# A hybrid block on eight cores: one ScalarE table set in the first stage, k's transposes right behind q's projection, and a second attention without turned weights

### What does this kernel compute?

```python
x = x + attn_a(layernorm(x))     # decayed linear attention, 16 heads of 16
x = x + ffn(layernorm(x))        # 4-bit weights with scales, low-rank additions, relu
x = x + attn_b(layernorm(x))     # random-feature attention, below
x = x + ffn(layernorm(x))

# attn_a: per block of tokens, slopes give the decays
scores = einsum(q, k) * exp(-slope * (i - j))  where i >= j
out = scores @ v + (q * q_decay) @ S

# attn_b
q = q * cos + rotate_half(q) * sin          # k likewise; rotate_half(x) = (-x2, x1)
def softmax_kernel(x, R):
    x = x / max(sqrt(sum(x * x)), 1e-6)
    p = x @ R.T                             # 8 features a head
    return concat([sin(p), cos(p)]) / sqrt(16)
```

### What was edited?

ScalarE loads one table set at the start that has both the logarithm and the exponential; the inverse deviation becomes exp(-0.5 * ln(variance + eps)) on ScalarE, and VectorE's reciprocal goes. The same holds for the inverse norm of the second attention. The table of constants comes in two loads, the masks later than the rest. In the first stage the order of the weights' parts changes: k's projection begins with the first half of the weights, q's projection follows without a dequantisation step between, k's transposes come right behind it, and one dequantisation step stands behind v's projection. The expansion of the selection table moves from GpSimd to VectorE, and GpSimd masks six query heads where it masked four. In the second attention the sine product takes the plain projection, and its rotation lies in a second random matrix, `r_turned`, whose rows are turned and signed; the weights `wb` shrink from 7 to 4 blocks of 128 columns. The features are sums of two matmuls in PSUM (cosine part with `r_block`, sine part with `r_turned`), and GpSimd adds no parts. All squares come ahead of all features. Some matmuls are added that only keep TensorE running.

```diff
             sp.dma_start(qkv_f[:, 0, :], wqkv[:, 0, :]).then_inc(s["qkv_in0"], 16)
+            sp.dma_start(vec[:], cols).then_inc(s["vec_in"], 16)
...
             sp.dma_start(lora_f, lora).then_inc(s["lora_in"], 16)
-            sp.dma_start(vec[:], cols).then_inc(s["vec_in"], 16)
             sp.dma_start(up_f[:].bitcast(I32), up_q).then_inc(s["up_in"], 16)
+            sp.dma_start(cst[:, C_CAUSAL:C_DELTA], table[:, C_CAUSAL:C_DELTA]).then_inc(s["masks_in"], 16)
...
             sp.wait_ge(s["qkv_lo"], 6)
-            sp.dma_start(wb_f[:], wb).then_inc(s["wb_in"], 16)
+            sp.dma_start(wb_f, wb).then_inc(s["wb_in"], 16)
...
                 pool.tensor_tensor(qkv_lo[:, kt, c0:c1], qkv_f[:, kt, c0:c1], low(qkv_hi[:, kt, c0:c1]), ALU.subtract).then_inc(s["qkv_lo"], 1)
+            pool.wait_ge(s["xn0"], SLOTS)
             qkv_low(0, D, 2 * D)
+            qkv_low(1, D, 2 * D)
             qkv_low(0, 0, D)
-            qkv_low(1, D, 2 * D)
             qkv_low(1, 0, D)
-            for kt in range(KT):
-                qkv_low(kt, 2 * D, 3 * D)
-            pool.wait_ge(s["table_in"], 16)
-            pool.tensor_scalar(sel_r[:], cst[:, C_SEL:C_ALL].unsqueeze(2).broadcast_to([P, 2 * SEL_TILES + ONES, QB]), 1.0, 0.0,
-                               ALU.mult, ALU.add).then_inc(s["sel_r"], 1)
-            pool.wait_ge(s["sel_r"], 1)
+            qkv_low(0, 2 * D, 3 * D)
+            pool.wait_ge(s["lora_lo"], 2)
+            qkv_low(1, 2 * D, 3 * D)
...
                                    ALU.mult).then_inc(s["decay_ready"], 1)
+            pool.wait_ge(s["masks_in"], 16)
...
             pool.wait_ge(s["qT_ready"], 2)
-            pool.tensor_tensor(q_heads[:, 1, 0:4, :], qT[:, 1, :].unsqueeze(1).broadcast_to([P, 4, NQ]),
-                               head_mask[:, 0:4].unsqueeze(2).broadcast_to([P, 4, NQ]), ALU.mult).then_inc(s["mask_pool"], 1)
+            for h0, h1 in ((0, 4), (4, POOL_HEADS)):
+                pool.tensor_tensor(q_heads[:, 1, h0:h1, :], qT[:, 1, :].unsqueeze(1).broadcast_to([P, h1 - h0, NQ]),
+                                   head_mask[:, h0:h1].unsqueeze(2).broadcast_to([P, h1 - h0, NQ]), ALU.mult).then_inc(s["mask_pool"], 1)
...
                 act.wait_ge(s["variances"], TILES_NORMALISED[nth])
-                act.activation(rs_t[:, t0:t1], mv[:, t0:t1, 1], ACT.Sqrt, bias=eps[:]).then_inc(s["sd_ready"], 1)
-            def load_table(nth, function):
-                act.activation(table_test[:, nth:nth + 1], eps[:], function)
-            act.dma_start(cst[:, C_IDENT:C_DELTA], table[:, C_IDENT:C_DELTA]).then_inc(s["ident_in"], 16)
+                act.activation(rs_t[:, t0:t1], mv[:, t0:t1, 1], ACT.Ln, bias=eps[:]).then_inc(s["var_log"], 1)
+                act.wait_ge(s["var_log"], nth + 1)
+                act.activation(rs_y[:, t0:t1], rs_t[:, t0:t1], ACT.Exp, scale=-0.5).then_inc(s["sd_ready"], 1)
+            def load_table(name):
+                act.preload_act_table_set(name)
+            act.dma_start(cst[:, C_IDENT:C_CAUSAL], table[:, C_IDENT:C_CAUSAL]).then_inc(s["ident_in"], 16)
             act.wait_ge(s["eps_set"], 1)
-            load_table(0, ACT.Sqrt)
+            load_table("natural_log_exp_and_others")
...
             act.activation(qkv_hi[:, 0, :], qkv_f[:, 0, :], ACT.Copy).then_inc(s["qkv_hi"], 1)
-            act.wait_ge(s["qkv_in1"], 16)
-            act.activation(qkv_hi[:, 1, :], qkv_f[:, 1, :], ACT.Copy).then_inc(s["qkv_hi"], 1)
...
                 act.activation(xT_hi[:, :, half * 2 * P:(half + 1) * 2 * P], features(T[half]), ACT.Copy).then_inc(s["hi0"], 1)
-            act.wait_ge(s["lora_in"], 16)
-            act.activation(lora_r, lora_f, ACT.Copy).then_inc(s["lora_hi"], 1)
-            load_table(1, ACT.Exp)
+                if half == 0:
+                    act.wait_ge(s["qkv_in1"], 16)
+                    act.activation(qkv_hi[:, 1, :], qkv_f[:, 1, :], ACT.Copy).then_inc(s["qkv_hi"], 1)
...
             act.mul(nslope_col[:], vec[:, V_SLOPE_COL:V_SLOPE_COL + KT], -1.0).then_inc(s["slopes_neg"], 1)
+            act.wait_ge(s["table_in"], 16)
+            act.activation(k_decay[:], vec[:, V_SLOPE:V_SLOPE + H], ACT.Exp, scale=cst[:, C_AGE:C_AGE + 1])
+            act.activation(blk_decay[:], vec[:, V_SLOPE_COL:V_SLOPE_COL + KT], ACT.Exp, scale=-float(P)).then_inc(s["exps_small"], 1)
+            act.wait_ge(s["slopes_neg"], 2)
+            def decays(h0, h1):
+                for h in range(h0, h1):
+                    ins = act.activation(decay[:, h, :], cst[:, C_DELTA:C_DELTA + P], ACT.Exp, scale=nslope[:, h:h + 1])
+                return ins
+            decays(0, 3)
+            act.wait_ge(s["lora_in"], 16)
+            act.activation(lora_r, lora_f, ACT.Copy).then_inc(s["lora_hi"], 1)
...
                 act.activation(kT[:, m, :], M[m][:, :], ACT.Identity, bias=vec[:, V_BQK + KT + m:V_BQK + KT + m + 1]).then_inc(s["kT_ready"], 1)
-            act.wait_ge(s["table_in"], 16)
-            act.wait_ge(s["slopes_neg"], 2)
-            def decays(hq):
-                for h in range(hq * HG, (hq + 1) * HG):
-                    ins = act.activation(decay[:, h, :], cst[:, C_DELTA:C_DELTA + P], ACT.Exp, scale=nslope[:, h:h + 1])
-                ins.then_inc(s["exps"], 1)
-            act.activation(k_decay[:], vec[:, V_SLOPE:V_SLOPE + H], ACT.Exp, scale=cst[:, C_AGE:C_AGE + 1])
-            act.activation(blk_decay[:], vec[:, V_SLOPE_COL:V_SLOPE_COL + KT], ACT.Exp, scale=-float(P)).then_inc(s["exps_small"], 1)
-            decays(0)
+            decays(3, HG).then_inc(s["exps"], 1)
...
                 act.activation(q_heads[:, 0, hh, :], qT[:, 0, :], ACT.Copy, scale=head_mask[:, hh:hh + 1]).then_inc(s["mask_act"], 1)
+            decays(HG, H).then_inc(s["exps"], 1)
+            act.wait_ge(s["masks_in"], 16)
...
             ins.then_inc(s["exps_small"], 1)
-            decays(1)
-            for hh in range(4, HG):
+            for hh in range(POOL_HEADS, HG):
...
             act.wait_ge(s["norm_sq"], 1)
-            act.activation(rs_y[:, 0:48], rs_t[:, 0:48], ACT.Sqrt).then_inc(s["norm_root"], 1)
-            load_table(3, ACT.Sin)
+            act.activation(rs_y[:, 0:48], rs_t[:, 0:48], ACT.Ln).then_inc(s["norm_log"], 1)
+            act.wait_ge(s["norm_log"], 1)
+            act.activation(rs_y[:, 0:48], rs_y[:, 0:48], ACT.Exp, scale=-0.5).then_inc(s["norm_root"], 1)
+            load_table("trig_and_small")
...
             squared_sines(3)
+            load_table("natural_log_exp_and_others")
...
                 dve.wait_ge(s["sd_ready"], nth + 1)
-                ln.done(dve.reciprocal(rs_y[:, cols_], rs_t[:, cols_]))
...
             first_statistics(2)
-            root_reciprocal(0, 1)
             first_statistics(3)
+            dve.wait_ge(s["sd_ready"], 1)
...
             normalise("0", [None, xin[:, 1, :]], range(1, 2))
-            root_reciprocal(2, 2)
+            dve.wait_ge(s["sd_ready"], 2)
...
                 split_lo("0", half + 1, slice(half * 2 * P, (half + 1) * 2 * P), features(T[half]))
+            dve.wait_ge(s["table_in"], 16)
+            dve.tensor_scalar(sel_r[:], cst[:, C_SEL:C_ALL].unsqueeze(2).broadcast_to([P, 2 * SEL_TILES + ONES, QB]), 1.0, 0.0,
+                              ALU.mult, ALU.add).then_inc(s["sel_r"], 1)
...
                                   row[:, W_BV:W_BV + D].rearrange("p (a b d) -> p a b d", b=2, d=HD), ALU.add).then_inc(s["v_ready"], 1)
+            part(1)
...
             def rotated_sin(f):
-                dve.scalar_tensor_tensor(out=q_sin[:, f, :], in0=QK[f][:, OWN:2 * OWN], scalar=vec[:, V_BROT + f:V_BROT + f + 1],
+                dve.scalar_tensor_tensor(out=q_sin[:, f, :], in0=QK[f][:, 0:OWN], scalar=vec[:, V_BQ + f:V_BQ + f + 1],
...
                 rotated_sin(f)
-            rotated_cos(2)
...
             dve.tensor_scalar(u, T[1][:, 0:48], NORM_MIN * NORM_MIN, None, ALU.max).then_inc(s["norm_sq"], 1)
+            rotated_cos(2)
...
             dve.wait_ge(s["norm_root"], 1)
-            nm.done(dve.reciprocal(y, y))
...
             keep_busy(O[0], WARM_START, v_pad[:, 0].rearrange("p h c -> p (h c)"))
+            keep_busy(O[0], 1, v_pad[:, 0, 0:HG].rearrange("p h c -> p (h c)"))
...
             transposes("0", T[0], (0, 1), 0)
+            keep_busy(O[0], 1)
...
                 cols_ = slice(half * 2 * P, (half + 1) * 2 * P)
-                for w in (qkv_hi, qkv_lo):
-                    if half == 0 and w is qkv_lo:
-                        pe.wait_ge(s["qkv_lo"], 3)
+                for kt in range(KT):
+                    if half == 0 and kt == 1:
+                        keep_busy(O[0], 2)
+                    pe.wait_ge(s["qkv_hi"], kt + 1)
                     for m in range(KT):
-                        for kt in range(KT):
-                            pe.matmul(M[m][:, cols_], w[:, kt, (KT + m) * P:(KT + m + 1) * P], xT_hi[:, kt, cols_],
-                                      start=half == 0 and kt == 0 and w is qkv_hi, stop=False)
```

(120 more changed lines are left out.)

1 line of the change is left out of this document (removed).

### Where does the old version spend its time?

One profiled execution on the slowest core, in us unless ns is written; L12 is line 12 of the kernel. 1 busy time (PEld: TensorE's weight loads), 2 busy tenths in 40 slices (PEclk: granted clock), 3 DMA queues, 4 the chain that ended last, 5 costly groups with the idle time before them and its releaser, 6 DMA issues.

```text
span 115.2 us, 2165 instructions; the slowest of 8 cores (113.4 to 115.2 us)
## 1 busy us (share of the span) xinstructions
PE 102.9 (89%) x844; PEld 86.3 (75%) x844; DVE 77.9 (68%) x184; ACT 55.3 (48%) x121; POOL 44.9 (39%) x42
## 2 busy tenths in 40 slices
PE   0943599999988999999999999999989999999990
PEld 0311598797334757579999999999979879799990
DVE  0493456787999979894669764469999956734211
ACT  5130699999980480484430432365944534232200
POOL 7005780691782999225996400610074000000000
PEclk9997559999999999999999999999999999999999
DMA  3999999991000020000000010000000000000011
GB/s 83 204 274 278 329 263 268 309 323 56 9 0 0 0 91 6 0 0 6 0 0 0 16 30 6 0 0 0 0 9 0 0 0 6 0 0 0 0 46 46
DMA packets 2761, 7.64 MB, mean 66 GB/s; under 512 B 448, under 2 KB 1088, under 8 KB 2496
## 3 DMA queue, kind: packets, MB, share of 16 engines
q1 hardware_dynamic: 2608, 7.45, 22.2%
q10 hardware_dynamic: 144, 0.07, 0.3%
HBM read 7.12 MB, written 0.26 MB: 64 GB/s over the span
## 4 chain that ended last, share of the span: by engine, by line
PE 69%; DVE 15%; DMA 8%; issue 2%; ACT 2%; SPq 1%; DVEq 0%
PE bank L1038 9%; PE bank L1040 9%; PE bank L1039 9%; DMA wb_f<-wqkv 8%; PE bank L1382 6%; PE bank L1194 4%; PE bank L1149 3%; DVE attending L275 3%; PE bank L1078 3%; PE bank L1053 3%; DVE v_pad L302 2%; PE bank L1209 2%; PE bank L1073 2%; PE bank L1265 2%; PE bank L1342 2%
## 5 line engine op out<-in xcount | busy, mean ns | idle before, releaser
L1194 PE MATMUL bank<-q_heads,kT 128*128 128x512 f32 x24 | 12.1, 605 | 0.8 <-DVE attending L275 0.8
L1038 PE MATMUL bank<-dn_hi,h_hi 128*128 128x256 f32 x40 | 11.5, 288 | 0.0
L598 ACT ACTIVATE h_hi<-bank 128x512 fp32r<-128x512 f32 x10 | 6.0, 600 | 11.1 <-PE bank L1040 9.2
L342 DVE SCALAR_TENSOR_TENSOR h_lows<-bank,h_hi 128x512 fp32r<-128x512 f32 x10 | 6.8, 687 | 6.7 <-ACT h_hi L598 6.7
L1039 PE MATMUL bank<-dn_hi,h_lows 128*128 128x256 f32 x40 | 11.3, 282 | 0.0
L1040 PE MATMUL bank<-dn_lo,h_hi 128*128 128x256 f32 x40 | 11.2, 280 | 0.0
L1038 PE MATMUL bank<-xT_hi,up_hi 128*128 128x256 f32 (+1 forms) x36 | 10.1, 280 | 0.0
L1039 PE MATMUL bank<-xT_hi,up_lo 128*128 128x256 f32 (+1 forms) x36 | 10.0, 279 | 0.0
L1040 PE MATMUL bank<-xT_lo,up_hi 128*128 128x256 f32 (+1 forms) x36 | 10.0, 279 | 0.0
L275 DVE TENSOR_TENSOR attending<-bank,decay 128x512 f32<-128x512 f32 x12 | 8.0, 681 | 0.1
L408 POOL TENSOR_TENSOR decay<-decay,cst 128x1024 f32<-128x1024 f32 x2 | 4.8, 2389 | 7.8 <-ACT decay L531 7.8
(11 more groups left out here) (203 smaller groups left out, 305.7 us busy)
## 6 DMA issues: line engine op xcount, KB each, us to landing
up_f<-up_q SPq DMA_DIRECT2D x1, 1024.0 KB, 12.6
dn_f<-dn_q SPq DMA_DIRECT2D x1, 1024.0 KB, 17.5
wb_f<-wb SPq DMA_DIRECT2D x1, 896.0 KB, 12.4
wb_f<-wqkv SPq DMA_DIRECT2D x2, 384.0 KB, 7.7
attending<-lora SPq DMA_DIRECT2D x1, 768.0 KB, 11.1
row<-rows SPq DMA_DIRECT2D x1, 576.0 KB, 14.7
xin<-x SPq DMA_DIRECT2D x2, 256.0 KB, 3.6
cst<-table SPq DMA_DIRECT2D x1, 372.5 KB, 9.7
```

The lines of the kernel that those rows point to most:

```text
L342: dve.scalar_tensor_tensor(out=dst, in0=ps, scalar=0.0, in1=low(h_hi[:, ms, cols_]), op0=ALU.max, op1=ALU.subtract).then_inc(s[f"h_lo{k}"], 1)
L598: act.activation(h_hi[:, ms, cols_], ps, ACT.Relu).then_inc(s[f"h_hi{k}"], 1)
L1038: pe.matmul(ps, a_hi, b_hi, start=start, stop=False)
L1194: pe.matmul(S[i % 2][:, :], slot_keys(kT[:, g, :], sl), q_heads[:, g, h0:h0 + nh, QSLICE[sl]], start=True, stop=True).then_inc(s["scores_r ...
```

### How fast was the old version?

| what | value |
|---|---|
| median of 3 runs (lowest to highest) | 117.09 us (116.13 to 117.1) |
| the profiled execution's own time | 117.59 us |
| its span, slowest core (of 8: 113.4 to 115.2) | 115.2 us |
| TensorE matmul busy | 102.9 us (89%) |
| VectorE (DVE) busy | 77.9 us (68%) |
| ScalarE (ACT) busy | 55.3 us (48%) |
| GpSimd (POOL) busy | 44.9 us (39%) |
| chain that ended last | PE 69%, DVE 15%, DMA 8% |
| mean granted TensorE clock, cores 0 to 7 | 0.970 to 1.000 |

### What did the forecast say?

It took VectorE's arrival at the first scores to bound the first stage, and TensorE's features to bound the phases. 1.0 + 2.4 - 0.45 = 2.95 us takes 117.09 to about 114.1 us, range 112.0 to 116.2.

### Faster or slower?

Faster: a run takes 2.9% less time than it did.

The kernel takes 113.24 us (median of 4 runs, 113.17 to 113.58), and the kernel before, run on the same chips, 116.69 us (116.13 to 117.1): a ratio of 0.9713, 95% interval 0.9657 to 0.9769, so 2.9% faster. The profiled execution took 113.2 us with spans of 109.7 to 111.1 us.

What follows compares the result with a forecast made beforehand.

Steps and rivals of the forecast that it cites:

- the first stage: First stage, new order of loads and weights: 1.0 us kept of about 2 us by which TensorE is free sooner.
- the second attention: Second attention, turned projections dropped: phases about 2.6 us earlier, less some 0.2 us given back, so 2.4 us gained.
- the 2 us by which it saw TensorE free sooner: First stage: k's projection begins on half the weights and the 1.28 us table load goes, freeing TensorE about 2 us sooner.
- its main step: First stage: when VectorE reaches the third up-weight slice (26.85) and first scores (28.91) counts, not when TensorE is free.
- the 18 matmuls: Second attention's turned projections: 18 matmuls of 256 columns, starting 0.12 us apart, go; 2.2 us.
- the norm's chain: Second attention: squares ahead of all features let the norm's chain end before the features do; no separate size.
- the start of the phases: Second attention: phases, which began at 77.75 after TensorE's features, should begin about 2.6 us earlier.
- a wait for GpSimd's addition of the parts: Second attention: the wait for GpSimd to add the parts goes too; no separate size.
- the hidden activation ahead of the sines: ScalarE, around the phases: the hidden activation ahead of the sines gives some 0.2 us back.
- The roots: Three normalisations on the path: logarithm and exponential replace root and reciprocal, about 0.15 us more each, 0.45 together.
- The case for a slower kernel: First stage loses 1.5 us by later low-rank weights, phases gain only 1.5: 117.5 us; slower by over 1%: 0.04.

### Why the prediction held in sum and missed in its terms

The prediction was 114.1 us, 2.95 below 117.09, and the kernel takes 113.24, 3.45 below the 116.69 measured beside it. The direction, the range and roughly the size were right; the division was not: 2.6 us came from the first stage where 1.0 was forecast, and 1.26 from the second attention where 2.4 was. That these two misses nearly cancelled is luck.

The main cause of the gain is the first stage. With the change's first stage alone, and the second attention as before, the kernel took 113.65 us against 116.59. Over eight cores the first scores come 1.5 us earlier, and from there to the layer norm another 1.07 us is saved. The prediction gave this term 1.0 us, half of the 2 us by which it saw TensorE free sooner, and here its main step failed. It looked at when VectorE reaches the first scores and ended the count there; it did not ask which engine would run beside which behind that. Before, GpSimd prepared the decayed q while VectorE selected the starting states, and two VectorE instructions of 0.47 us took 1.95 to 2.52 us together. In the changed kernel ScalarE's exponentials come earlier, GpSimd, which masks them first, is done some 4 us earlier, where the selections come only 1.5 us earlier, and the two take 0.95 us. Making GpSimd wait with the decayed q until the selections, and nothing else, brought 1.97 us for the two and took back 0.83 us of the 1.07 us.

The part up to the first scores was also under-counted, 1.0 forecast, 1.5 measured. That the time at which VectorE gets there counts, and not when TensorE is free, was the right way to look at it: the new order pays because v's projection no longer waits for VectorE's first weight slice. With k's transposes put back behind two dequantisation steps, 0.6 us of the 1.5 were lost on cores with the full clock (median; TensorE's exact order of before was not rebuilt). The other 0.9 us come from what leads up to the first slice and from TensorE standing ready sooner; whether loads, the single table set or the selection table's new engine gave it was not separated. TensorE's clock is not what gave it: the fastest core of before had a granted clock of 1.000, and its last addition ended 3.76 us earlier after the change, against 3.97 us on the slowest, which had 0.970 (the lower level from about 10 to 17 us).

The second attention was forecast at 2.4 us and gave 1.26: its projections are shorter by the 18 matmuls, as said (2.27 us on the slowest core, 2.2 forecast), and the norm's chain does end before the features, as said. The mis-sized term is the start of the phases, 2.6 us earlier by the forecast, 1.33 by the trace. The forecast took the saving of the projections whole and forgot the price beside it. In the chain that ends at the phases, the features now take 2.63 us instead of 1.88, since a sum of two products in PSUM makes twelve products out of eight; the filling adds 0.77 us and the squares 0.29. The forecast also counted a wait for GpSimd's addition of the parts, and the trace of before shows none: on every core TensorE was busy for the whole of the 8.20 us from its first projection on (69.20 to 77.40 on the slowest). What it did not count on the other side is that 0.89 us of the value projection moved behind the features. VectorE is idle 1.36 us ahead of the phases. Without the filling the phases began 0.45 us earlier, on the cores that kept their clock. The 0.2 us that the hidden activation ahead of the sines was to give back is 0.07 us at the last layer norm, although the first sine comes 0.67 us later behind the phases than before.

The roots were forecast to cost 0.45 us, 0.15 in each of three normalisations, and cost 0.03 to 0.04 each: an exponential of 0.20 us stands where a reciprocal of 0.17 us stood. The forecast named the reciprocal that goes, and no row of it gives a term for the 0.15 us that it still set.

The case for a slower kernel, later low-rank weights and other waits at the phases, did not come: the first weight slice began 0.31 us earlier on the mean of the cores.

### What carries over to other kernels?

When an engine off the path moves in time, look through the path for the instructions that it used to run beside: here two VectorE instructions with both inputs in SBUF had cost double because of GpSimd, and the gain of 0.8 us appeared in two instructions that no line of the diff touches. When work is taken out ahead of a wait, write down the whole row that ends last before and after, with what is put in and what is moved behind the wait; 2.3 us of matmuls taken out gave 1.3. And in a stretch of short matmuls, try the filling both ways and look at the granted clock of every core, since 0.45 us saved there cost 3.9 to 4.4 us on the cores whose clock fell.

### What did the runs show of the hardware that was not expected?

TensorE's granted clock fell although its records show it busy. Without filling, core 0 is shown busy for 2.90 of 3.00 us and then 4.00 of 4.00, with squares of 8 columns and features of 64 columns, and the granted clock went to 0.59 in the second of these windows. Core 1 of the same execution had the same matmuls and the same 0.10 us of idle time, and stayed at 1.00; what decides between the two is open. The filling of the kernel after keeps it at 1.00 on all cores of its profile there, but not for certain: in the profiled execution with the decayed q at the selection, which has the same filling, core 3 took 22.51 us behind the phases where the seven others took 19.01 to 19.04.

VectorE and GpSimd did not share: a VectorE instruction of 0.47 us with both inputs in SBUF became one of 1.49 us beside a GpSimd instruction of 1.37 us, and one with an input in PSUM kept its 0.34 us. Instruction by instruction the delay can be read from the two ends, 0.28 us apart.
